# Output projection of an attention layer in three fp32r passes, its input turned ahead of the gates, one weight part rounded at the step's end

## The chip, the cores and the metric

The kernel runs on one core of a Trainium2 chip. The metric is the device time of one execution in microseconds (us). Engines in the profile: PE is TensorE (PEld its weight loads), DVE is VectorE, ACT is ScalarE, POOL is GpSimd, SP is SyncE.

## The reference

A layer over x of (2, 1024, 256), all in float32:

```python
x = x + xattn(layernorm(x), ctx)      # 16 heads of 16, 77 keys: softmax(q k^T / 4) v, then out @ w_o.T
x = x + ffn(layernorm(x))             # 8 experts of 256 -> 256 -> 256 (silu(x w1) * (x w3)) w2
                                      # top 2 of sigmoid(x gate_w) + bias, plus one shared expert
```

The change lies in `out @ w_o.T`, 2048 x 256 by 256 x 256.

## The kernel before

The 2048 tokens are 16 tiles of 128. The first half of the kernel is a loop of 16 steps in which every engine has its own written order, and the tiles are at different points of their way: step i does scores, maxima, exponentials and transposes of the probabilities for tile i, the queries of tile i+1, the values product (attended) and the output projection of tile i-1, the transpose of the normalised tile i-3 and the gates of tile i-4. Then comes an end of the stage, written out by hand, in which the last tiles are projected and routed and the shared expert begins, and then the expert stage: 39 tiles of rows gathered from lists in memory, beside the shared expert. Every engine waits by semaphores, and each runs its instructions strictly in their order.

A product in three passes (`product`, L981) splits both operands in a high part, rounded to fp32r by ScalarE, and a low part, the rest, which VectorE or GpSimd subtracts; it issues high x low, low x high and high x high. Scores and the experts' products are made so. The output projection (`projected`, L1064) is a plain f32 product of two contraction tiles (KT = 2), each 128 x 128 by 128 x 256; the trace shows two matmuls for each, four in all.

The way of one tile to its projection, as step i does it for tile i-1: `attended` on PE (L1046); `divided` on VectorE (L661) divides by the row sums and writes attn; `attn_transposed` on PE (L1059) turns it into a PSUM bank, between the first four and the other six transposes of the probabilities; ScalarE copies it (attn_t, in `copied`, L468), behind the logits and ahead of the three copies of the turned probabilities (`probs_out`); PE projects at the end of the step (L1069). `residual` (L645) adds it on VectorE in the next step, and from there come the second layernorm (GpSimd's powers in `norm_scale`, L392, ScalarE's `normed_rows`, L507), `normed_transposed` (L1073), `gates` (L1081), the routing on VectorE (`route_choice`, `route_masks`, `ranks_picked`, `placed`) and `scatter` on GpSimd (L400), two indirect DMAs a tile.

A step's order on PE: scores, attended, `peaks` (a transpose of the maxima), `shifted`, ranks in some steps, queries, gates, transposes of the probabilities with attn between them, normed_transposed, projected. On ScalarE: normed_rows, tokens_t, two weight parts, peaks, a third weight part, two exponentials, q_hi, logits, attn_t, three probs_out. On VectorE: maxima (L794), residual, ranks_picked in some steps (9, 13, 15), divided, query_low (q_lo, L671), small statistics, and the placing and choice of the routing.

The experts' weights come in 27 parts of 512 columns through four stages of SBUF (w_stage), three parts in each of the steps 2 to 8 and two in 9 to 11: SP loads a part once its stage is free, ScalarE rounds it (`high_parts`, L490), GpSimd subtracts (`low_part`, L409). wo is loaded by SP (L305) behind six tiles of x turned (768 KB) and ahead of those of resid. At the end of the stage VectorE runs, in this order, residual(14), masks, divided(15), ranks_picked, placed, shared_low(4), shared_low(5), hidden(0), route_choice, residual(15).

## Time and profile before

| | us |
|---|---|
| three runs: median | 296.95 |
| lowest, highest | 296.66, 297.79 |
| profiled execution, its own time | 297.13 |
| its span in the trace | 295.4 |
| PE busy | 280.3 |
| VectorE busy | 184.3 |
| ScalarE busy | 165.9 |
| GpSimd busy | 141.2 |

Times in the profile count from the first instruction. "Idle" of an instruction is its engine's time before it with nothing to do, followed by what ended it. Matmuls are pipelined: each lasts some 0.28 to 0.5 us in the trace but the next starts earlier, so what a matmul costs is the distance to the next start. Steps 1 to 15 lie between 18 and 134 us, the end of the stage between 134 and 159 us, the expert stage after 163 us.

### The profile page before, as it was taken

To read this page: it belongs to the slowest core of one execution; us is meant where nothing else is said; L and a number is where in the kernel's file an instruction comes from. 1 tells how busy PE (TensorE), PEld (TensorE's weight loads), DVE (VectorE), ACT (ScalarE), POOL (GpSimd) and SP (SyncE) were. 2 spreads that over 40 slices of the span, in tenths; PEclk is the share of its full clock that TensorE was granted. 3 is DMA by queue.
4 is the path that set the end of the run, shared out by engine and by line. 5 is a ranking of instruction groups with operands and counts; after the bars stand their busy time and mean duration, and the time that the engine had idled before them with its cause. 6 is when DMAs were issued, how large, how long until landed. Compare 5 with 4: busy or idle time off the path is not lost.

```text
span 295.4 us, 6574 instructions
## 1 busy us (share of the span) xinstructions
PE 280.3 (95%) x1995; PEld 246.3 (83%) x1995; DVE 184.3 (62%) x700; ACT 165.9 (56%) x405; POOL 141.2 (48%) x232
## 2 busy tenths in 40 slices
PE   8689999999999999999995899999999999999976
PEld 7478889888889889888774788888888888888865
DVE  0738655556665777867874476666666666653663
ACT  2146887788766665657432255666665555555421
POOL 8002976666668851677661013333333333333360
PEclk9999999999999999999999799999999999999998
DMA  7269733333341120212264223333333333211797
GB/s 235 22 129 390 255 107 110 104 97 91 103 125 40 36 75 1 75 73 76 92 187 102 78 58 108 109 110 108 103 105 103 109 110 101 83 55 53 264 365 244
DMA packets 27356, 35.37 MB, mean 120 GB/s; under 512 B 8155, under 2 KB 18651, under 8 KB 27323
## 3 DMA queue, kind: packets, MB, share of 16 engines
q1 hardware_dynamic: 20288, 24.30, 27.3%
q0 software_dynamic: 3408, 9.41, 9.1%
q10 hardware_dynamic: 3627, 1.25, 1.6%
q8 instruction: 18, 0.29, 0.5%
q14 instruction: 15, 0.12, 0.1%
HBM read 22.07 MB, written 12.87 MB: 118 GB/s over the span
## 4 chain that ended last, share of the span: by engine, by line
PE 87%; DMA 4%; DVE 3%; ACT 2%; issue 1%; POOL 1%; SPq 0%; DVEq 0%; POOLq 0%
PE psum L983 14%; PE psum L985 13%; PE psum L984 13%; PE psum L1053 12%; PE psum L989 9%; PE psum L1042 6%; PE psum L1007 5%; PE psum L1069 5%; PE psum L1036 2%; PE psum L1087 2%; DMA value_rows<-hid 1%; DMA lists<-rows,dest 1%; PE psum L1121 1%; POOL lists L405 1%; PE psum L1126 1%
## 5 line engine op out<-in xcount | busy, mean ns | idle before, releaser
L445 POOL DMA_INDIRECT results<-probs_t,place x39 | 37.3, 955 | 78.8 <-ACT probs_t L552 78.8
L1053 PEld LDWEIGHTS psum<-vals,probs_t 128*128 128x128 f32 x320 | 38.0, 192 | 3.4 <-issue 2.6
L414 POOL TENSOR_TENSOR w_lo<-w_stage,w_hi 128x256 fp32r<-128x256 f32 x54 | 37.8, 730 | 5.9 <-ACT w_hi L493 5.9
L1053 PE MATMUL psum<-vals,probs_t 128*128 128x51 f32 x320 | 39.8, 274 | 0.5 <-DVE vals L620 0.5
L794 DVE TENSOR_REDUCE row_max<-psum 128x16 f32<-128x1232 f32 x16 | 23.1, 1441 | 26.6 <-PE psum L985 26.6
L405 POOL DMA_INDIRECT lists<-rows,dest x32 | 31.5, 985 | 10.5 <-issue 7.6
L537 ACT ACTIVATE act_s<-psum,share 128x256 f32<-128x256 f32 x39 | 18.5, 475 | 31.9 <-PE psum L985 31.9
L847 DVE TENSOR_TENSOR h_lo<-psum,h_hi 128x256 fp32r<-128x256 f32 x55 | 23.3, 423 | 20.9 <-ACT h_hi L468 20.9
L983 PE MATMUL psum<-w_lo,x_hi 128*128 (+1 forms) x82 | 35.7, 435 | 0.0
L983 PE MATMUL psum<-w_lo,h_hi 128*128 (+1 forms) x110 | 32.0, 291 | 2.4 <-DVE h_lo L847 2.2
L985 PE MATMUL psum<-w_hi,x_hi 128*128 (+1 forms) x82 | 32.4, 395 | 0.0
L984 PE MATMUL psum<-w_hi,x_lo 128*128 (+1 forms) x82 | 32.2, 393 | 0.0
L985 PE MATMUL psum<-w_hi,h_hi 128*128 (+1 forms) x110 | 31.5, 287 | 0.0
L984 PE MATMUL psum<-w_hi,h_lo 128*128 (+1 forms) x110 | 31.4, 286 | 0.0
L843 DVE SCALAR_TENSOR_TENSOR hid<-psum,share,act_s 128x256 f32<-128x256 f32 x39 | 18.8, 483 | 14.3 <-ACT act_s L537 14.3
L983 PEld LDWEIGHTS psum<-w_lo,h_hi 128*128 128x128 f32 x110 | 21.2, 193 | 6.9 <-DVE h_lo L847 4.1
L468 ACT ACTIVATE h_hi<-psum 128x256 fp32r<-128x256 f32 x55 | 20.9, 379 | 9.9 <-PE psum L989 9.8
L389 POOL TENSOR_TENSOR rstd<-ve,minus_half 128x1 f32<-128x1 f32 x16 | 9.2, 574 | 35.3 <-DVE ve L643 35.3
L482 ACT ACTIVATE probs<-psum,rstd 128x616 f32<-128x616 f32 x32 | 23.0, 771 | 4.7 <-PE psum L1036 4.7
L1042 PE MATMUL psum<-ident,probs 128*128 128x128 f32 x160 | 23.3, 276 | 0.3 <-ACT probs L482 0.3
L552 ACT ACTIVATE probs_t<-psum,share 128x256 f32<-128x256 f32 x39 | 18.5, 475 | 8.6 <-PE psum L985 8.6
L984 PEld LDWEIGHTS psum<-w_hi,h_lo 128*128 128x128 f32 x110 | 21.2, 193 | 2.0
(169 smaller groups left out, 677.4 us busy)
## 6 DMA issues: line engine op xcount, KB each, us to landing
w_stage<-in_ffn SPq DMA_DIRECT2D x27, 256.0 KB, 2.8
probs<-lists SPq DMA_DIRECT2D x39, 131.0 KB, 2.1
w_hi<-results SPq DMA_DIRECT2D x6, 512.0 KB, 6.0
out_x<-resid SPq DMA_DIRECT2D x6, 256.0 KB, 3.0
lists<-pad_rows SPq DMA_DIRECT2D x9, 131.0 KB, 3.2
w_hi<-results SPq DMA_DIRECT2D x4, 256.0 KB, 9.8
x_t<-in_xt SPq DMA_DIRECT2D x1, 896.0 KB, 9.3
resid<-in_x SPq DMA_DIRECT2D x1, 896.0 KB, 11.3
```

Of the source, the lines that this page charges most:

```text
L405: pool.indirect_dma_start(lists, bass.IndirectOffsetOnAxis(ap=dest[:, n:n + 1], axis=0), rows[:, cols(slot, ROW)], None).then_inc(scat[slo ...
L414: pool.tensor_tensor(w_lo[:, to], w_stage[:, of], w_hi[:, to].bitcast(F32), ALU.subtract).then_inc(s["split_lo"], 1)
L445: pool.indirect_dma_start(results, bass.IndirectOffsetOnAxis(ap=place[:, j:j + 1], axis=0), y_rows[:, cols(par)], None).then_inc(b_out[par ...
L482: act.activation(v3(probs[:, cols(g, HALF_COLS)], 2), v3(psum[:, 2 * g * BANK:2 * (g + 1) * BANK], 2)[:, :, 0:BANK_COLS], ACT.Exp, scale=r ...
L794: dve.tensor_reduce(v3(row_max[:, :], 4)[:, :, 0:HEADS_PER_BANK], score_view, axis=AXX, op=ALU.max).then_inc(s["maxed"], 1)
L847: tt(h_lo[:, :], ht_b[:, 0:DIM], h_hi[:, :].bitcast(F32), ALU.subtract).then_inc(s["b_h_low"], 1)
L983: mm(to, ah, bl, start=start, stop=False, skip_group_check=not group)
L984: mm(to, al, bh, start=False, stop=False, skip_group_check=not group)
L985: return mm(to, ah, bh, start=False, stop=stop and group, skip_group_check=not group)
L989: last = pe.transpose(to[:, cols(kt, P)], source[:, cols(kt, P)], ident[:, :])
L1042: last = pe.transpose(bank[TURNED_BANK[c // 4]][:, cols(c % 4, P)], probs[:, cols(c, P)], ident[:, :])
L1053: last = mm(o_b[:, head_base(c) * HV:(head_base(c) + VHEADS) * HV], probs_t[:, cols(c, P)], vals[:, cols(batch * CHUNKS + c, VHEADS * HV)] ...
```

## The change

wo is loaded into the place that held wq (hence the wait for centred, after which wq is no longer read) and split: ScalarE rounds it to wo_hi at the head of step 1, GpSimd subtracts wo_lo. The turned attn is copied into h_hi (rounded) and VectorE makes h_lo (attended_low) behind query_low; `projected` calls `product`, six fp32r matmuls for four f32 ones. attn of a tile is written into that tile's columns of x_t. attn_transposed goes ahead of gates on PE, its copy ahead of logits on ScalarE, and the third weight part of a step from behind the peaks to the step's end. Small tiles share memory with others (mean_of with hid, th and its like with v_rows0).

```diff
--- before.py
+++ after.py
@@ -173,10 +173,11 @@
-    wq_c, wo = (sb(n, KT * DIM) for n in ("wq_c", "wo"))
-
-    attn_both = sb("attn_both", 2 * DIM)
-    wq, attn, attn_t = attn_both[:, :], attn_both[:, 0:DIM], attn_both[:, DIM:2 * DIM]
+    wq_c = sb("wq_c", KT * DIM)
+    wo_hi, wo_lo = sb("wo_hi", KT * DIM, F32R), sb("wo_lo", KT * DIM, F32R)
+
+    w_in_full = sb("w_in_full", KT * DIM)
+    wq = wo = w_in_full[:, :]
@@ -188,7 +189,6 @@
-    mean_of = sb("mean_of", P)
@@ -213,7 +213,8 @@
-    th, score, ranked, top8 = (sb(n, 4 * EXPERTS) for n in ("th", "score", "ranked", "top8"))
+
+    th, score, ranked, top8 = (v_rows0[:, cols(n, 4 * EXPERTS)] for n in range(4))
@@ -240,6 +241,8 @@
     v_raw = hid[0:KEYS, 0:BATCH * DIM]
+
+    mean_of = hid[:, 0:P]
@@ -302,7 +305,8 @@
             sp.dma_start(turned[:, 3:9, :], xt_tiles[:, 3:9, :]).then_inc(s["xt2_in"], 16)
-            sp.dma_start(wo[:, :], wot).then_inc(s["wo_in"], 16)
+            sp.wait_ge(s["centred"], 1)
+            sp.dma_start(wo, wot).then_inc(s["wo_in"], 16)
             sp.dma_start(resid_tiles[:, 3:9, :], x_tiles[:, 3:9, :]).then_inc(s["x2_in"], 16)
@@ -416,6 +420,11 @@
             query_scale(0)
             for i in range(TILES):
+                if i == 1:
+                    pool.wait_ge(s["wo_high"], 1)
+                    for kt in range(KT):
+                        pool.tensor_tensor(wo_lo[:, cols(kt)], wo[:, cols(kt)], wo_hi[:, cols(kt)].bitcast(F32),
+                                           ALU.subtract).then_inc(s["wo_low"], 1)
                 for t in SCATTERS.get(i, ()):
                     scatter(t)
@@ -558,6 +567,9 @@
             for i in range(TILES):
+                if i == 1:
+                    act.wait_ge(s["wo_in"], 16)
+                    act.activation(wo_hi[:, :], wo, ACT.Copy).then_inc(s["wo_high"], 1)
                 if live(i - 3):
                     normed_rows(i - 3)
@@ -566,18 +578,18 @@
                 peaks(i)
-                high_parts(parts_at(i)[2:])
                 exponentials(i, 0)
                 exponentials(i, 1)
                 if live(i + 1):
                     copied(q_hi[:, :], q_b[:, 0:DIM], "q_ps", i + 2, "q_high")
+                if live(i - 1):
+                    copied(h_hi[:, :], a_b[:, 0:DIM], "at_ps", i, "at_out")
                 if live(i - 4):
                     logits(i - 4)
-                if live(i - 1):
-                    copied(attn_t[:, :], a_b[:, 0:DIM], "at_ps", i, "at_out")
                 probs_out(i, 0)
                 probs_out(i, 1)
                 probs_out(i, 2)
+                high_parts(parts_at(i)[2:])
@@ -587,7 +599,7 @@
             normed_rows(TILES - 2)
-            copied(attn_t[:, :], a_b[:, 0:DIM], "at_ps", TILES, "at_out")
+            copied(h_hi[:, :], a_b[:, 0:DIM], "at_ps", TILES, "at_out")
             logits(TILES - 3)
@@ -663,8 +675,12 @@
                 dve.wait_ge(s["inv_done"], t + 1)
-                tt(v3(attn[:, :], HEADS), heads[:, :, 0:HD],
+                tt(v3(x_t[:, cols(t)], HEADS), heads[:, :, 0:HD],
                    row_inv[:, :].unsqueeze(2).to_broadcast([P, HEADS, HD]), ALU.mult).then_inc(s["normed"], 1)
+
+            def attended_low(t):
+                dve.wait_ge(s["at_out"], t + 1)
+                tt(h_lo[:, :], a_b[:, 0:DIM], h_hi[:, :].bitcast(F32), ALU.subtract).then_inc(s["at_low"], 1)
@@ -809,6 +825,9 @@
                     query_low(i + 1)
+                if live(i - 1):
+                    attended_low(i - 1)
+                if live(i + 1):
                     stats_mean(i + 1)
                     stats_variance(i + 1)
@@ -895,6 +914,7 @@
             placed(before)
+            attended_low(TILES - 1)
             shared_low(4)
             shared_low(5)
             hidden(0)
@@ -1059,15 +1079,15 @@
             def attn_transposed(t):
                 pe.wait_ge(s["normed"], t + 1)
                 need(pe, s["x1_done"], t)
-                transposed(a_b, attn).then_inc(s["at_ps"], 1)
+                transposed(a_b, x_t[:, cols(t)]).then_inc(s["at_ps"], 1)
 
             def projected(t):
                 if t == 0:
-                    pe.wait_ge(s["wo_in"], 16)
-                pe.wait_ge(s["at_out"], t + 1)
+                    pe.wait_ge(s["wo_low"], KT)
+                pe.wait_ge(s["at_low"], t + 1)
                 for kt in range(KT):
-                    last = mm(a_b[:, 0:DIM], attn_t[:, cols(kt, P)], wo[:, cols(kt)],
-                              start=kt == 0, stop=kt == KT - 1)
+                    last = product(a_b[:, 0:DIM], [v[:, cols(kt, P)] for v in (h_hi, h_lo)],
+                                   [v[:, cols(kt)] for v in (wo_hi, wo_lo)], start=kt == 0, stop=kt == KT - 1)
                 last.then_inc(s["o_ps"], 1)
@@ -1152,12 +1172,12 @@
                 if live(i + 1):
                     queries(i + 1)
+                if live(i - 1):
+                    attn_transposed(i - 1)
                 if live(i - 4):
                     gates(i - 4)
                 pe.wait_ge(s["exped"], 2 * i + 1)
                 probs_transposed(i, 0, 4)
-                if live(i - 1):
-                    attn_transposed(i - 1)
                 pe.wait_ge(s["exped"], 2 * i + 2)
```

## Rows read from the trace of the kernel before

**Rows 1.** The page, part 4: the chain that ended last, by engine

```profile
PE 87%; DMA 4%; DVE 3%; ACT 2%; issue 1%; POOL 1%; SPq 0%; DVEq 0%; POOLq 0%
```

**Rows 2.** The chain of waits, step 10: start, us, what

```profile
94.34 0.87 PE psum L1069 x4
```

**Rows 3.** Timeline, steps 9 and 10: start, us, engine, line, instruction [idle before]

```profile
84.12 0.42 DVE L666 TENSOR_TENSOR attn_both<-psum,row_inv 128x256 f32<-128x256 f32 x1
84.50 0.51 PE L1087 MATMUL psum<-gate,x_t 128*128 128x8 f32 x4
...
92.25 0.51 PE L1087 MATMUL psum<-gate,x_t 128*128 128x8 f32 x4
...
93.13 0.42 DVE L671 TENSOR_TENSOR q_lo<-psum,q_hi 128x256 fp32r<-128x256 f32 x1 [0.93 <-ACT q_hi L468]
...
93.51 0.38 ACT L468 ACTIVATE attn_both<-psum 128x256 f32<-128x256 f32 x1 [0.41 <-PE psum L989]
...
94.18 1.03 PE L1069 MATMUL psum<-wo,attn_both 128*128 128x256 f32 x4
```

**Rows 4.** Timeline, PE's weight loads before and after the scores of step 10

```profile
87.38 0.19 PEld L983 LDWEIGHTS psum<-k_lo,q_hi 64*128 64x128 f32 x2 [0.33 <-issue]
...
88.44 1.86 PEld L1053 LDWEIGHTS psum<-vals,probs_t 128*128 128x128 f32 x16 [0.18 <-issue]
```

**Rows 5.** Timeline, ScalarE, step 1

```profile
21.90 0.28 ACT L468 ACTIVATE peak_t<-psum 128x128 fp32r<-128x128 f32 x1 [3.62 <-PE psum L1028]
```

**Rows 6.** Timeline, PE, start of the expert stage

```profile
163.21 0.41 PE L989 MATMUL psum<-ident,probs 128*128 128x128 f32 x2 [3.76 <-DMA probs<-lists]
```

**Rows 7.** Timeline, SP's queue

```profile
18.74 0.43 SPq L305 DMA_DIRECT2D wo<-in_wo  x1
```

**Rows 8.** DMA issues: what, queue, count, KB each, median us to landing

```profile
resid<-in_x SPq DMA_DIRECT2D x1, 768.0 KB, 7.7
...
rows<-in_wk SPq DMA_DIRECT2D x1, 256.0 KB, 3.5
...
wo<-in_wo SPq DMA_DIRECT2D x1, 256.0 KB, 6.1
```

**Rows 9.** Groups by line and form: count, busy us, mean ns, idle before

```profile
L493 ACT ACTIVATE w_hi<-w_stage 128x512 fp32r<-128x512 f32 x27 | 16.3, 644 | 2.3 <-DMA w_stage<-in_ffn 2.3
```

**Rows 10.** Stretches: length, busy us of each engine, granted clock, DMA share, GB/s

```profile
10.10:13.50 3.40, 2.35 (x19) 1.45 (x16) 2.09 (x5) 0.60 (x1) 0.57 (x1) 1.00 0.13 13
283.20:286.60 3.40, 1.53 (x11) 1.29 (x11) 2.08 (x4) 0.77 (x2) 2.33 (x3) 1.00 1.05 386
286.60:290.00 3.40, 3.40 (x12) 2.88 (x11) 3.37 (x7) 0.00 (x0) 0.00 (x0) 0.50 0.90 305
163.74:167.15 3.41, 3.41 (x13) 2.93 (x12) 1.14 (x5) 0.68 (x2) 0.00 (x0) 0.50 0.44 120
```

**Rows 11.** Timeline, PE, expert stage: first of six product matmuls, what follows them

```profile
201.96 0.28 PE L983 MATMUL psum<-w_lo,h_hi 128*128 x1
...
202.66 0.38 PE L989 MATMUL psum<-ident,hid 128*128 128x128 f32 x2
```

**Rows 12.** Timeline, step 2, VectorE and PE

```profile
31.80 0.42 DVE L671 TENSOR_TENSOR q_lo<-psum,q_hi 128x256 fp32r<-128x256 f32 x1 [0.75 <-ACT q_hi L468]
...
32.26 1.10 PE L1069 MATMUL psum<-wo,attn_both 128*128 128x256 f32 x4
```

**Rows 13.** Timeline, step 15, VectorE and PE

```profile
130.88 0.42 DVE L666 TENSOR_TENSOR attn_both<-psum,row_inv 128x256 f32<-128x256 f32 x1
...
131.16 0.66 PE L1042 MATMUL psum<-ident,probs 128*128 128x128 f32 x4 [0.26 <-ACT probs L482]
```

**Rows 14.** Timeline, end of the stage, PE and VectorE

```profile
139.54 1.13 PE L1069 MATMUL psum<-wo,attn_both 128*128 128x256 f32 x4 [0.67 <-ACT attn_both L468]
...
140.71 0.42 DVE L648 TENSOR_TENSOR resid<-resid,psum 128x256 f32<-128x256 f32 x1
...
144.13 0.38 PE L989 MATMUL psum<-ident,rows 128*128 128x128 f32 x2
```

More of the change, by code:

```diff
@@ L263, in layer_kernel @@
         "w_in0 w_in1 w_in2 w_in3 split_hi split_lo "
-        "filled masked pads_done k_ps k_high k_low k_masked head_rows v_ps v_out v_stored v_in0 v_in1 v_done "
+        "filled masked pads_done k_ps k_high k_low k_masked head_rows v_ps v_out v_stored v_in0 v_in1 v_done wo_high wo_low "
         "mean_ps centred "
         "ln1_step rstd1_done q_ps q_high q_low s_ps maxed peak_ps peak_out shifted exped pt_ps pt_out "
-        "pv_ps inv_done normed at_ps at_out o_ps x1_done ln2_step rstd2_done xn2_done "
+        "pv_ps inv_done normed at_ps at_out at_low o_ps x1_done ln2_step rstd2_done xn2_done "
         "t2_ps t2_out gate_ps tanh_g route_step rank_ps rank_read place_step dest_done "
@@ L460, in _ @@
             act.dma_start(ctx_t, ctxt).then_inc(s["ctx_in"], 16)
-            act.dma_start(wq[:, :], wqt).then_inc(s["wq_in"], 16)
+            act.dma_start(wq, wqt).then_inc(s["wq_in"], 16)
             act.dma_start(wv, wvt).then_inc(s["wv_in"], 16)
@@ L779, in _ @@
             dve.wait_ge(s["mean_ps"], 1)
-            tt(v3(wq_c[:, :], KT), v3(wq[:, :], KT), a_b[:, 0:DIM].unsqueeze(1).to_broadcast([P, KT, DIM]),
+            tt(v3(wq_c[:, :], KT), v3(wq, KT), a_b[:, 0:DIM].unsqueeze(1).to_broadcast([P, KT, DIM]),
                ALU.subtract).then_inc(s["centred"], 1)
```

## Prediction, made before the change was built or run

> **What bounds the kernel now.** I read the page first: the chain that ended last is 87% PE [rows 1]. The reader should then ask whether the attention stage, where the change lies, is PE's too. The chain of waits inside that stage has the projection L1069 as a link of 0.87 us [rows 2], once in each step (one 128-token tile), and the steps are 7.75 us apart (gates at 84.50 and 92.25 [rows 3]). From 31 to 130 us PE has no wait longer than the 0.33 us of its weight loads before the score products [rows 4], the same in all these steps, so nothing but PE's own work sets the pace: a matmul saved there is time saved. Two places are not like this. At the start, ScalarE stands idle for 3.62 us until the maxima of tile 1 reach it [rows 5]; at the end of the stage the chain leaves PE for VectorE's routing, GpSimd's scatters and the landing of lists, after which PE waits 3.76 us [rows 6].
>
> I forecast against the profiled execution's own 297.13 us (span 295.4 and 1.7 around it). It stands 0.18 above the median 296.95, which I take off at the end. A measurement of this kernel can tell about 0.5%, 1.5 us, from no change.
>
> **1. The new wait at the start.** wo's load stays where it was in SP's queue: the wait put before it (centred) is met at 8.5 us and the load issues at 18.74 [rows 7]. It lands 6.1 us later, at 24.8 [rows 8]. Until now its first user was PE's projection of tile 0, which comes after the exponentials and transposes of step 1 and lost next to nothing to it. Now ScalarE waits for it at the head of step 1, and queued behind that wait is the copy of tile 1's peaks, which ran at 21.90; PE's shift waits for that copy, the exponentials for the shift, and everything after for them [rows 5]. ScalarE would start at 24.86, round 128x512 in 0.64 us (the row of the same form, L493 [rows 9]; the next instruction begins some 0.1 before its end), and copy the peaks at 25.4: **3.5 us** late. Nothing hides it: PE has only two chunks of attended(0) left. GpSimd's two subtractions for wo_lo end before tile 0's projection, which is itself 3.5 us later, and the scale behind them is not needed until the next step's exponentials. Bounds for the landing: 3.5 us after issue, as wk's load, gives 0.95 us of stall; 7.7, as the load of resid behind it, gives 5.1 [rows 8]. I take 6.1, the same load at the same place behind the same 768 KB.
>
> **2. The clock.** PE would idle some 3.5 us. After 3.76 us of idling the granted clock was 0.50 (1.2 GHz) from 163.74 to 167.15; it fell again from 286.6 to 290.0, PE having stood idle for over half of the time since 283.2, and it held after 10.1 to 13.5, where PE was busy 2.35 us [rows 6, 10]. A fall as long as those costs at most half of its 3.4 us, 1.7; part of it lies beside ScalarE's 1.44 us of exponentials or in the pause itself. I take **1.1**, with 0 and 1.7 as bounds.
>
> **3. The product itself.** Before: four f32 matmuls, 0.87 us on the chain [rows 2]. After: six fp32r ones of 256 columns. The same six in the expert stage run from 201.96 to the next operation at 202.66, 0.70 us [rows 11]. Gain 0.17 a step. The pause before the scores I leave alone: a like pause (0.18) follows the scores too [rows 4], where their 64-row tiles end, so it seems to belong to the tiles and not to the type. The Trainium skill (FP8 and Floating Point Precision, TensorE Precision Notes) says that true FP32 takes four passes through the array. By that count three passes would cost 0.65, a gain of 0.22 a step and 2.4 over eleven steps; the row of the same six matmuls gives 0.70, and I go by it.
>
> Whether the gain arrives hangs on h_hi and h_lo being ready. In step 10 PE's turning of attn moves from behind the first transposes to ahead of gates at 92.25; its input is ready some 0.4 before. ScalarE's idle 0.41 before its copy goes, the copy runs near 93.0 to 93.4, VectorE subtracts behind q_lo (93.13 to 93.56), 0.42 more, done near 93.9; PE reaches the product at 94.18 [rows 3]. So 0.25 us is over, and probs_t are out 0.3 earlier, behind PE in any case. Steps 4 to 14 gain 11 x 0.17 = **-1.85**.
> Steps 1 to 3 have no gates, so PE arrives sooner. Step 2: q_lo runs 31.80 to 32.22, the subtraction ends near 32.57, PE was there at 32.26 [rows 12]: 0.35 lost, plus 0.1 for a weight load no longer hidden, less the gain. Step 1 is alike, step 3 has 0.1 of wait: together **+0.5**.
> In steps 9 and 13, where ranks are picked first, the quotient ends at 84.54 while PE would turn it at 84.50 [rows 3], and the exposed weight load comes on top: 0.2 each, **+0.4**.
>
> **4. Step 15.** It has no queries to cover the quotient (130.88 to 131.30). PE now stands at it before gates, which ended before PE's wait for the exponentials and the first transposes at 131.16 [rows 13]. Turning (two transposes at 0.11) and gates (some 0.4) then push these to 131.95. With the turn gone from its old place, the product starts 0.5 later and is 0.17 shorter: **+0.35**.
>
> **5. The end of the stage.** VectorE's subtraction for tile 15 waits for ScalarE's copy, the one that PE waited 0.67 us for until 139.54. Queued behind it are two shared_low, hidden(0) (0.4 us each, as q_lo's 0.42 [rows 3]) and route_choice, which had filled the 1.0 us up to residual(15) at 140.71; all had run in free time. The subtraction ends at 139.95, the others at 141.9 (two of them overlap their neighbours by 0.1), residual starts 1.2 us late. Through GpSimd's scale and ScalarE's rows this reaches PE's turning of tile 15, before at 144.13 [rows 14], now near 144.8 (PE itself would be there 0.3 late): **+0.7**. From there the chain to ranks, dest and the last four scatters is unbroken. GpSimd stood waiting for the last dest as it was, so its own later start is absorbed.
>
> **6. At nothing.** The third part's rounding moves behind probs_t. Before, it stood beside PE's shift, for which ScalarE waits anyway (the exponentials start as long after the maxima in steps of three parts as in steps of two), so it hid; now it lies in ScalarE's idle time before the next peaks. GpSimd's half of it and the reload of its stage come later too, with four stages in hand and a step of three parts. If that cover went, normed_rows would be late by under a us once. The aliases (th in v_rows0, mean_of in hid) move no instruction.
>
> **Sum:** 3.5 + 1.1 - 1.85 + 0.5 + 0.4 + 0.35 + 0.7 = +4.7. 297.13 + 4.7 = 301.8, and 0.2 less against the median: **301.6 us**, 1.6% slower.
>
> **Rivals.**
> (a) The clock holds, all else as forecast: 300.5. For it: the clock held through the smaller idle times at the start. Against: this one is nearly as long as the 3.76 us after which it fell. Chance 0.16.
> (b) Not slower: the weights are there in time. Place: ScalarE's wait in step 1; price 3.5 + 1.1; it decides with the landing before about 22.6, from where the stall is under 1.35 and the clock holds. All that is left is +0.1: 297.0. For it: wk's load took 3.5 us. Against: 768 KB stand ahead and the DMA engines are nearly full. Chance 0.08.
> (c) The pause before the scores is the price of following f32, and goes with it: 0.2 x 14 = 2.8 less, 298.8. The equal pause after the scores speaks against. Chance 0.08.
> (d) The halves are late in every step, not only the first three: by 0.15 in steps 4 to 14, and the gain of 0.17 unmade, eleven times, +3.5: 305.1. Only if ScalarE's copy stays behind the logits; the order says otherwise. Chance 0.05.
> (e) b and c together: 294.2, faster. Chance 0.03.
> (f) The third part does not hide and delays the stages of weights, half a us a step in seven steps, 305.1. Chance 0.02.
> The forecast itself holds 0.58; its own bounds (landing a us either way, clock 0 to 1.7) reach from 299.8 to 303.2.
>
> **Range** 298.9 to 303.4: it takes in a and the forecast's bounds and the edge of c. Slower by over 0.5% (above 298.4): 0.58 + 0.16 + 0.08 + 0.05 + 0.02, less a little of c, 0.86. Within: 0.10. Faster: 0.04.
>
> **What would show it.** ScalarE: wo_hi starting at 24.9 after an idle time ended by the DMA wo, peak_t of step 1 at 25.4 for 21.90. Granted clock of 0.5 for a stretch that begins between 24 and 27. Steps 4 to 14 at 7.58 apart for 7.75, a third part's w_hi after probs_t. PE waiting for h_lo in steps 1, 2, 3 and for the quotient in steps 9, 13, 15. In the tail residual(15) 1.2 us later against the projection of tile 14. The forecast is wrong if the first pause is under 2 us, or if the steps shorten by more than 0.3.

## The result, and the profile after

The changed kernel took 303.7 us (median of 9 runs, 301.2 to 305.24) beside 296.8 for the kernel before (median of 10, 296.07 to 297.79): ratio 1.0222, 95% interval 1.019 to 1.0254. It is slower, as forecast, but by 6.9 us where 4.7 were forecast, and the median lies 0.3 above the range's end of 303.4; the interval of the ratio, 302.6 to 304.5 us on the forecast's 296.95, reaches over that end. The profiled execution took 304.48, span 302.7. In the page's chain PE's share fell from 87% to 76%: time moved from PE's work into waits. (Here and below, ratios leave out runs over 1.5% above the fastest of their kernel and medians do not, so for x1, x8, x11 and x13, whose times spread by more than that, the ratio speaks for the lower 9 of 12, 6 of 10, 3 of 6 and 2 of 6 runs and the profile is of one of the others.)

```profile
PE 76%; DMA 9%; DVE 6%; issue 2%; SPq 2%; ACT 2%; POOL 2%; POOLq 0%
```

The best ruler is the start of VectorE's maxima (row_max), one in each step; each number is that start in the two profiled executions:

| stretch | before | after | difference |
|---|---|---|---|
| up to the maxima of step 1 | 19.59 | 19.11 | -0.48 |
| step 1 to 2 | 7.81 | 11.82 | +4.01 |
| step 2 to 3 | 7.06 | 9.70 | +2.64 |
| step 3 to 4 | 7.39 | 7.48 | +0.09 |
| step 4 to 15 | 85.66 | 84.43 | -1.23 |
| step 15 to the last scatter | 28.18 | 30.71 | +2.53 |
| last scatter to the span's end | 139.67 | 139.49 | -0.18 |

The sum is +7.38, the difference of the spans. The -0.48 is itself a sum: the maxima of step 0 came 1.14 sooner in this execution (11.36 for 12.50), and the step behind them took 0.66 longer, with a stretch of half clock from 14.9 on. That stretch is not the change's doing: x7 and x9 have it too (from 14.5 and 15.1), and x2, x3 and x4, with the same code up to there, have none. Here is the timeline of steps 1 and 2 after, ScalarE, VectorE, GpSimd and PE:

```profile
17.56 0.43 SPq L309 DMA_DIRECT2D w_in_full<-in_wo  x1
...
22.44 0.63 ACT L572 ACTIVATE wo_hi<-w_in_full 128x512 fp32r<-128x512 f32 x1 [4.61 <-DMA w_in_full<-in_wo]
22.98 0.26 ACT L477 ACTIVATE peak_t<-psum 128x128 fp32r<-128x128 f32 x1
...
23.29 0.42 PE L1056 MATMUL psum<-of_head,peak_t 32*128 32x308 f32 x4 [1.79 <-ACT peak_t L477]
...
26.83 1.20 ACT L502 ACTIVATE w_hi<-w_stage 128x512 fp32r<-128x512 f32 x2
27.58 3.40 POOL L418 TENSOR_TENSOR w_lo<-w_stage,w_hi 128x256 fp32r<-128x256 f32 x4 [0.26 <-ACT w_hi L502]
...
28.01 2.39 DVE L630 TENSOR_TENSOR vals<-act_s,val_mask 128x160 f32<-128x160 f32 x3
...
30.32 0.71 DVE L632 COPY vals<-val_mask 128x30 f32<-128x30 f32 x1
30.93 1.43 DVE L810 TENSOR_REDUCE row_max<-psum 128x16 f32<-128x1232 f32 x1
...
32.41 0.48 PE L1048 MATMUL psum<-ident,row_max 128*128 128x128 f32 x1 [2.08 <-DVE row_max L810]
```

There are two waits of PE, not one. The first (1.79 us) is the one forecast: ScalarE waits for wo, and peak_t comes 3.87 us after the maxima of tile 1 (19.11) where it came 2.31 after them before (19.59, 21.90 [rows 5]); so it is 1.6 late. The second (2.08 us) was not forecast. VectorE's values(1), three multiplies that put the second batch's values behind the head mask, ran at 28.01, beside GpSimd's first subtractions for the expert weights (27.58 to 30.98). The same place in the kernel before, VectorE, ScalarE and GpSimd:

```profile
26.61 0.79 DVE L618 TENSOR_TENSOR vals<-act_s,val_mask 128x160 f32<-128x160 f32 x3
...
27.32 0.18 DVE L620 COPY vals<-val_mask 128x30 f32<-128x30 f32 x1
...
27.65 1.30 ACT L493 ACTIVATE w_hi<-w_stage 128x512 fp32r<-128x512 f32 x2 [1.58 <-DMA w_stage<-in_ffn]
28.36 2.80 POOL L414 TENSOR_TENSOR w_lo<-w_stage,w_hi 128x256 fp32r<-128x256 f32 x4 [2.42 <-ACT w_hi L493]
```

There the multiplies are over before GpSimd starts, because ScalarE stands idle for the first part of the weights and rounds it only at 27.65. In the changed kernel that part has landed by the time ScalarE, held up by wo, comes to it: it rounds at 26.83 without a wait, GpSimd starts 0.43 before VectorE instead of 1.75 behind it, and the three multiplies last 2.39 and the copy 0.71.

Next, the four longest stretches at the lower clock, and then the stretches ahead of the second and the third of them (columns as in [rows 10]):

```profile
14.90:18.30 3.40, 3.05 (x16) 2.68 (x17) 1.41 (x7) 2.36 (x5) 0.55 (x1) 0.50 0.54 55
31.90:38.80 6.90, 6.39 (x31) 6.02 (x32) 3.72 (x13) 3.53 (x7) 1.29 (x3) 0.51 0.16 51
137.80:141.20 3.40, 3.40 (x19) 3.40 (x17) 2.00 (x14) 3.34 (x6) 2.00 (x2) 0.50 0.13 43
171.90:175.30 3.40, 3.40 (x14) 3.01 (x13) 1.40 (x6) 0.45 (x2) 0.00 (x0) 0.50 0.48 118
```
```profile
28.50:31.90 3.40, 1.83 (x16) 1.70 (x16) 3.40 (x5) 0.00 (x0) 2.48 (x4) 1.00 1.03 348
134.40:137.80 3.40, 2.49 (x26) 2.14 (x25) 2.08 (x11) 2.36 (x6) 2.33 (x4) 0.99 0.29 106
```

The granted clock is 0.5 (1.2 GHz) for 6.8 us in steps 2 and 3, behind a stretch in which PE was busy 1.83 of 3.40 us, and once more in step 15. It held through the first pause. The kernel before has its first fall at 163.74 [rows 10].

In the middle the product does what it should. Timeline of PE, step 11: first of the six matmuls, last of them, and the scores behind them:

```profile
99.63 0.37 PE L1003 MATMUL psum<-wo_lo,h_hi 128*128 128x256 f32 x1
...
100.31 0.28 PE L1005 MATMUL psum<-wo_hi,h_hi 128*128 128x256 f32 x1
...
100.52 0.42 PE L1003 MATMUL psum<-k_lo,q_hi 64*128 64x308 f32 x2
```

The product and the pause behind it take 0.89 us (99.63 to 100.52); the pause of about 0.2 before the scores is still there. Steps are 7.60 to 7.65 apart for 7.75 to 7.78; those from 9 to 10 and from 13 to 14 are 7.88 and 7.91 for 7.85 and 7.90. Lastly the tail, PE and VectorE:

```profile
136.38 0.44 PE L1009 MATMUL psum<-ident,x_t 128*128 128x128 f32 x2 [0.91 <-DVE x_t L678]
...
138.79 0.56 PE L1003 MATMUL psum<-wo_lo,h_hi 128*128 128x256 f32 x1
...
146.39 0.42 DVE L683 TENSOR_TENSOR h_lo<-psum,h_hi 128x256 fp32r<-128x256 f32 x1 [1.84 <-ACT h_hi L477]
...
146.87 0.39 PE L1003 MATMUL psum<-wo_lo,h_hi 128*128 128x256 f32 x1 [1.13 <-DVE h_lo L683]
...
148.70 0.40 DVE L660 TENSOR_TENSOR resid<-resid,psum 128x256 f32<-128x256 f32 x1
```

PE waits for the quotient in step 15 and for h_lo of the last tile, as the forecast said. residual(15), the last line, starts 9.91 us after the projection of tile 14 (138.79) where it was 7.95 before (132.76 to 140.71): 1.96 later for the 1.2 forecast, with 3.4 us of half clock in between.

### The profile page after: what moved, and what is told of

It reads as the page before. It is cut to its first block, busy times and chain, and to the rows that moved or that the text cites. A ratio compares the mean times of both kernels' runs of the same rounds, so it can differ in the third digit from the quotient of the medians.

```text
span 302.7 us, 6657 instructions
## 1 busy us (share of the span) xinstructions
PE 281.5 (93%) x2027; PEld 250.9 (83%) x2027; DVE 192.0 (63%) x716; ACT 166.6 (55%) x406; POOL 143.7 (47%) x234
## 4 chain that ended last, share of the span: by engine, by line
PE 76%; DMA 9%; DVE 6%; issue 2%; SPq 2%; ACT 2%; POOL 2%; POOLq 0%
PE psum L1003 13%; PE psum L1005 12%; PE psum L1004 12%; PE psum L1073 11%; PE psum L1009 8%; PE psum L1062 6%; PE psum L1027 5%; DMA w_hi<-results 3%; PE psum L1056 2%; PE psum L1107 2%; DMA w_in_full<-in_wo 2%; DMA lists<-rows,dest 1%; DMA value_rows<-hid 1%; DMA results<-probs_t,place 1%; SPq L341 1%
## 5 line engine op out<-in xcount | busy, mean ns | idle before, releaser
L1073 PEld LDWEIGHTS psum<-vals,probs_t 128*128 128x128 f32 x320 | 38.9, 197 | 2.9 <-issue 2.9
L1073 PE MATMUL psum<-vals,probs_t 128*128 128x51 f32 x320 | 40.7, 277 | 0.0
L477 ACT ACTIVATE h_hi<-psum 128x256 fp32r<-128x256 f32 x71 | 27.1, 381 | 9.8 <-PE psum L1009 9.7
L477 ACT ACTIVATE probs_t<-psum 128x512 f32<-128x512 f32 (+1 forms) x48 | 22.2, 530 | 3.4 <-PE psum L1062 2.3
## 6 DMA issues: line engine op xcount, KB each, us to landing
x_t<-in_xt SPq DMA_DIRECT2D x1, 896.0 KB, 10.2
```

The source lines that it names most:

```text
L477: act.activation(to, source, ACT.Copy).then_inc(s[done], 1)
L1073: last = mm(o_b[:, head_base(c) * HV:(head_base(c) + VHEADS) * HV], probs_t[:, cols(c, P)], vals[:, cols(batch * CHUNKS + c, VHEADS * HV)] ...
```

## The experiments

My theory: the loss starts with ScalarE's wait for wo, which costs its own length, moves values(1) beside GpSimd, and lets the clock fall; the rest is the quotient's waits. The rivals: the wait costs its own length alone; the splitting itself is slow; the losses of the tail are their own. Three columns tell them apart: how late peak_t of step 1 is against 2.31 us behind the maxima; maxima 1 to maxima 3 (14.88 us before); maxima 15 to the last scatter (28.18 before). They come from each kernel's one profiled execution; "before" is the median beside which it was timed.

| kernel | median (range) | before | ratio, 95% | peak_t late | maxima 1 to 3 | tail |
|---|---|---|---|---|---|---|
| the change | 303.7 (301.2 to 305.24) | 296.8 | 1.0222 (1.019 to 1.0254) | 1.6 | 21.52 | 30.71 |
| x1, load first | 298.56 (297.29 to 305.69) | 295.98 | 1.0081 (1.0046 to 1.0115) | 1.5 | 18.77 | 31.93 |
| x2, values alone | 304.22 (302.46 to 305.37) | 295.98 | 1.0268 (1.0184 to 1.0351) | 3.5 | 20.34 | 30.93 |
| x3, keep clock | 303.44 (302.45 to 303.79) | 295.98 | 1.0246 (1.0173 to 1.032) | 3.1 | 20.65 | 30.92 |
| x4, tail later | 302.56 (301.19 to 303.2) | 295.98 | 1.021 (1.0135 to 1.0285) | 3.5 | 20.57 | 30.52 |
| x10, load early | 302.93 (301.4 to 303.41) | 296.28 | 1.0214 (1.0179 to 1.0249) | 0.0 | 18.43 | 30.66 |
| x11, x10, tail and turn | 301.86 (298.06 to 303.76) | 296.28 | 1.0106 (1.0055 to 1.0157) | 1.8 | 19.40 | 29.05 |
| x6, third part only | 297.04 (295.72 to 299.92) | 296.28 | 1.0024 (0.9992 to 1.0055) | 0.0 | 14.88 | 28.44 |
| x8, beside | 299.08 (294.75 to 301.12) | 296.28 | 1.0036 (0.9997 to 1.0075) | 0.0 | 16.98 | 29.81 |
| x13, wait only | 303.6 (298.61 to 304.43) | 297.35 | 1.012 (1.0052 to 1.0187) | 3.1 | 20.38 | 30.07 |
| x7, turn late | 302.92 (300.46 to 304.08) | 297.35 | 1.0197 (1.016 to 1.0235) | 1.6 | 18.12 | 29.32 |
| x9, all moves | 300.15 (297.39 to 302.08) | 297.35 | 1.007 (1.003 to 1.011) | -0.3 | 15.18 | 29.00 |
| x14, start and holds | 297.77 (297.46 to 300.47) | 297.35 | 1.0035 (1.0009 to 1.006) | 0.0 | 15.44 | 29.69 |

**x1: wo's load ahead of x turned.** SP issues it before the 768 KB instead of behind them.

```diff
+            sp.wait_ge(s["centred"], 1)
+            sp.dma_start(wo, wot).then_inc(s["wo_in"], 16)
             sp.dma_start(turned[:, 3:9, :], xt_tiles[:, 3:9, :]).then_inc(s["xt2_in"], 16)
-            sp.wait_ge(s["centred"], 1)
-            sp.dma_start(wo, wot).then_inc(s["wo_in"], 16)
```

> The changed kernel with the load of wo issued ahead of the 768 KB of x turned. Theory A (several costs): wo lands some 3.5 us after its issue, near 20, ScalarE has rounded it before the peaks of tile 1 arrive near 21, so its wait costs nothing; VectorE's masking of the second batch's values (three multiplies in step 1 to 2) stays slow as long as GpSimd's first subtractions of weights run beside it. 1.8 us less than the changed kernel, plus up to 1.7 if the granted clock no longer falls early: 300 to 302 us. Rival B (the wait for wo is the whole cost at the start, the slow multiplies are its consequence): 5 to 6 us less, near 298. Rival C (the load is no faster in front, the engines of the DMA being full): no difference, 303.7.

Nine of its twelve runs lie from 297.3 to 300.3, two thirds of the loss gone by one line moved. Its profile fell on one of the others (303.82): wo landed 4.5 us after its issue at 18.45, peak_t was 1.5 late all the same, and values(1) took 1.32 with its copy 0.71. The load's place counts, then, but it does not settle the start.

**x2: GpSimd's first subtraction held until values(1) is done.**

```diff
+                if i == SPLIT_FROM:
+                    pool.wait_ge(s["v_done"], 2 * (VHEADS + 1))
                 for n in parts[:2]:
                     low_part(n)
```

> The changed kernel with GpSimd holding its first subtraction of expert weights until VectorE has masked the second batch's values. Theory A (VectorE and GpSimd slow one another where both read two operands of SBUF): the three multiplies take 0.8 us together again for 2.39, the copy behind them 0.2 for 0.71, PE's wait of 2.08 us for the maxima of tile 2 goes, 2.1 us less and up to 3.4 more where the clock no longer falls at 32: 299 to 302 us. Rival B (the multiplies are slow because the DMA of act_s or the transfers that fill SBUF are in the way): they stay at 2.4 us and the time at 303.7.

Timeline of x2, ScalarE, PE, VectorE and GpSimd:

```profile
24.55 0.26 ACT L479 ACTIVATE peak_t<-psum 128x128 fp32r<-128x128 f32 x1
...
24.86 0.63 PE L1058 MATMUL psum<-of_head,peak_t 32*128 32x308 f32 x4 [3.46 <-ACT peak_t L479]
...
30.56 0.79 DVE L632 TENSOR_TENSOR vals<-act_s,val_mask 128x160 f32<-128x160 f32 x3
31.26 0.18 DVE L634 COPY vals<-val_mask 128x30 f32<-128x30 f32 x1
...
31.53 2.78 POOL L418 TENSOR_TENSOR w_lo<-w_stage,w_hi 128x256 fp32r<-128x256 f32 x4 [1.65 <-ACT w_hi L504]
```

Apart from GpSimd the multiplies are back at 0.79 and the copy at 0.18. The hold is not what parted them, though: in this execution ScalarE's own rounding of the weights came only at 30.37, and in x4, with the same stall and no hold, the multiplies took 0.79 and only the copy 0.76. That the neighbour slows them is shown better by x8, and by x10 beside x14. And the time did not get better. In this execution wo landed 6.0 us after its issue, peak_t was 3.5 us late, exactly the stall that was forecast, and the clock fell from 22.6 to 29.4. One cost went and the other grew.

**x3: PE kept busy in both pauses** with nine idle f32 products (18 matmuls in the trace) in each, extra work whose result is unused.

```diff
+                if i == 2:
+                    for _ in range(9):
+                        mm(r_b[:, 0:P], ident[:, :], ident[:, :])
                 peaks(i)
                 if live(i - 1):
                     attended(i - 1, VALUE_SPLIT, CHUNKS)
+                if i == 1:
+                    for _ in range(9):
+                        mm(r_b[:, 0:P], ident[:, :], ident[:, :])
                 shifted(i)
```

> The changed kernel with 18 matmuls of ident by ident into a bank that nobody reads, nine in each of the two pauses of PE in steps 1 and 2 (work added, no result of it used). Theory A (the pauses cost the clock besides their own length): no half clock from 32 to 39, that is 2.5 to 3 us less than the changed kernel, near 301; the pauses themselves stay. Rival B (the clock costs nothing there, as PE waits for others at that point): 303.7 or a little more.

No clock of 0.5 before 136 us, and step 2 to 3 takes 7.28 us where the change took 9.70: that +2.4 was the clock. The whole is no faster, since here the stall was 3.1 us, values(1) 2.39 again, and the idle products stand in PE's queue.

**x4: attended_low(15) behind the shared expert's work** at the end of the stage.

```diff
-            attended_low(TILES - 1)
             shared_low(4)
             shared_low(5)
             hidden(0)
+            attended_low(TILES - 1)
```

> The changed kernel with VectorE's subtraction for tile 15 behind shared_low(4), shared_low(5) and hidden(0) in place of ahead of them. Theory A (what is queued behind that wait for ScalarE's copy costs 0.7 us through residual(15)): residual(15) comes 1.0 us sooner against the last steps, 0.5 to 0.7 us less: 303.1. Rival B (the end of the stage is slow through the clock at 137.8 alone): no difference that can be told, 303.7.

The tail is 30.52 for 30.71, and with the same line moved between x7 and x9 it is 29.00 for 29.32. The change's own order took 30.93, 30.92 and 30.66 in x2, x3 and x10, so single profiles of it differ by as much as the move gives: at most 0.1 to 0.4 us hang on that order, less than the 0.7 I had put down for the end of the stage.

**x10: wo loaded at about 7 us into the place of wk**, which makes the wait disappear. ScalarE's first normed rows also wait for GpSimd's wo_lo, here and in x11 and x14.

```diff
-    wq = wo = w_in_full[:, :]
+    wq, wo = w_in_full[:, :], wk
...
+            sp.wait_ge(s["k_ps"], 1)
+            sp.dma_start(wo, wot).then_inc(s["wo_in"], 16)
...
+                if i == 3:
+                    act.wait_ge(s["wo_low"], KT)
```

> The changed kernel with wo loaded by SP right after k_ps (about 7 us, some 10 us before x turned) into the place of wk, which is no longer read then; nothing else is moved but ScalarE's first normed row of step 3's stage, which waits for GpSimd's second half of wo. Theory A (the new wait of ScalarE for wo is the root: it costs its own length, pushes values(1) beside GpSimd's first w_lo, and leaves PE idle so that the clock falls): no idle time of ScalarE ended by wo in step 1, peak_t within 0.3 us of row_max, values(1) at 0.8 us for one, no granted clock of 0.5 between 20 and 45 us; what is left is -11 x 0.15 for the product, +0.5 in steps 1 to 3, +0.4 in steps 9 and 13, +0.35 in step 15 and +0.7 at the end of the stage, that is +0.3, and up to 1.5 more if the clock falls in step 15 for the wait there: 297.1 to 298.6 beside a kernel before of 296.8. Theory B (values(1) is slow and the clock low for another reason, such as the two halves' work itself): the stall goes but values(1) stays at 2.4 us and the clock falls once: 300 to 302. Theory C (moving the load early delays x turned and the first steps by its 256 KB): maxima of tile 0 later by 0.7 us or more, 298 to 299.5.

Missed: 302.93. The stall is gone (peak_t 2.30 after the maxima), but the collision has only moved. Timeline of x10, VectorE's values(0) and GpSimd's wo_lo:

```profile
18.67 1.86 DVE L632 TENSOR_TENSOR vals<-v_rows,val_mask 128x160 f32<-128x160 f32 x3 [1.21 <-DMA v_rows<-value_rows]
18.67 1.67 POOL L426 TENSOR_TENSOR wo_lo<-rows,wo_hi 128x256 fp32r<-128x256 f32 x2 [0.57 <-ACT wo_hi L572]
...
20.68 1.99 PE L1075 MATMUL psum<-vals,probs_t 128*128 128x51 f32 x16 [1.62 <-DVE vals L634]
```

ScalarE finds wo there and rounds at once, GpSimd's two subtractions begin with the multiplies of values(0), which take 1.86 for 0.80, PE waits 1.62 us for them (0.48 before), the maxima of tile 1 come at 20.53 for 19.59, which the table's column of maxima 1 to 3 leaves out, and the clock falls at 23.4; values(1) then comes late too (1.32, copy 0.71), and the clock falls again at 33.7. The wait for wo is thus one way to set this off, not the only one.

**x11: x10 with the tail of x4 and the turn of x7.**

> The same, and two more orders written by hand: attended_low of tile 15 behind shared_low and hidden(0) on VectorE, and PE's turning of attn later in steps 9 and 13 (behind gates) and in step 15 (behind the first transposes). Theory A: each of the three waits that the first profile of the changed kernel shows is real time of PE or VectorE and goes: 0.4 in steps 9 and 13, 0.35 in step 15 and up to 0.7 at the end of the stage, 1.0 to 1.5 us below the kernel with the early load alone; 295.5 to 297 beside a before of 296.8, so at best 1 us faster than before. Theory B (the end of the stage is bound by another chain, as the single look at attended_low alone moved the last scatter by only 0.2): 0.4 to 0.6 below the early load alone. Steps 9 to 10 and 13 to 14 should be 7.65 apart for 7.88 in both.

Steps 9 to 10 and 13 to 14 take 7.71 and 7.72 for 7.89 in x10, and the tail 29.05 for 30.66, with no half clock in it where x10 had 3.4 us, so the expected 1 to 1.5 us less (and more) is there behind step 9. The start went as in x10 and worse, with 10.2 us at half clock from 20.7, and peak_t late by that.

**x6: the third part's rounding moved alone**, in the kernel before.

```diff
                 peaks(i)
-                high_parts(parts_at(i)[2:])
...
                 probs_out(i, 2)
+                high_parts(parts_at(i)[2:])
```

> The kernel before with one part of the change alone: the third weight part of a step is rounded by ScalarE at the step's end, not at its start. Theory A (it fills idle time at either place): step distances equal to before within 0.03 us, time equal within 0.5%, ratio 0.997 to 1.003. Rival (at the start it had covered nothing and at the end it delays GpSimd's half, the stage's reload and so normed_rows): 0.3 to 0.5 us in each of the seven steps of three parts, 299 to 300.5. Rival the other way (it had held up the exponentials): 0.1 to 0.3 less a step, 295 to 296.

No difference: the steps are 7.75 to 7.78 apart, 1 to 3 14.88, 1.0024 (0.9992 to 1.0055).

**x8: four GpSimd subtractions put beside values(1)** in the kernel before; added work, its result unused.

```diff
+                if i == 1:
+                    pool.wait_ge(s["wo_in"], 16)
+                    pool.wait_ge(s["k_masked"], 8)
+                    for n in range(4):
+                        to = (x2_hi, x2_lo)[n // 2][:, cols(n % 2)]
+                        pool.tensor_tensor(to, wo[:, 0:DIM], wo[:, DIM:], ALU.subtract).then_inc(s["beside"], 1)
...
+                if i == 8:
+                    act.wait_ge(s["beside"], 4)
```

> The kernel before with four more subtractions on GpSimd, 128x512 each, reading wo in step 1 just when VectorE begins values(1); their results are not used, so this adds work and takes none away. Theory A (values(1) is slow because it runs beside GpSimd's subtractions, whatever the tile is): VectorE's three multiplies of values(1) take 1.5 to 2.4 us in all or each up to three times their 0.8 before, the copy behind them 0.7 for 0.2, PE waits about 2 us for row_max of tile 2; before + 1.5 to 2.5 us, and up to 1.7 more where the clock falls behind the pause. Theory B (their slowness in the changed kernel comes from the late start, the halves or the DMA traffic at 27 us): values(1) stays at 0.8, time within 0.3%.

The four are of 128x256 each, not 128x512. Timeline of x8, VectorE and GpSimd:

```profile
26.19 0.79 DVE L626 TENSOR_TENSOR vals<-act_s,val_mask 128x160 f32<-128x160 f32 x3
26.43 1.87 POOL L424 TENSOR_TENSOR x_hi<-wo 128x256 fp32r<-128x256 f32 x2 [8.47 <-DVE k_lo L633]
26.90 0.75 DVE L628 COPY vals<-val_mask 128x30 f32<-128x30 f32 x1
```

Half right. GpSimd started 0.24 us after VectorE. The multiplies kept their 0.79, GpSimd's first two took 1.87 where the next two took 1.42, and the copy behind took 0.75 for 0.18. Maxima of tile 2 came 0.58 later (8.39 for 7.81), not 2; the clock fell at 30.0, and step 2 to 3 took 8.60 for 7.06. The ratio, of the lower six of ten runs, is 1.0036 (0.9997 to 1.0075); the median of all is 2.8 us above the kernel before. So who is late depends on who starts first. The Trainium skill (SBUF — State Buffer, SBUF: two separate sides) states that a VectorE instruction with two SBUF inputs and a GpSimd one that reads SBUF exclude each other for the whole instruction, the later one blocked. By that rule each of the three multiplies in the changed kernel waits for a GpSimd subtraction that began before it, and the rows here agree: 2.39 for 0.79 there, GpSimd's 0.45 of delay here.

**x13: the wait alone**, in the kernel before: nothing is split, the product stays f32.

```diff
             for i in range(TILES):
+                if i == 1:
+                    act.wait_ge(s["wo_in"], 16)
```

> The kernel before with one thing added: ScalarE waits for wo at the head of step 1, as in the changed kernel; the product stays f32 in one pass and nothing is rounded. Theory A (the wait starts the whole loss at the start, and what follows it is VectorE's values(1) falling beside GpSimd's first w_lo, and the clock): wo landed 4.5 to 6.1 us after its issue in the profiles so far, so here between 23.2 and 24.9, and peak_t of step 1 comes then, 1.3 to 3.0 us late (its rounding of 0.64 is not here); values(1) moves from 26.6 to 28 or later, where w_lo begins at 28.4, and takes over 1.2 for 0.8 in all or in part; granted clock of 0.5 for one stretch before 35 us; step 15 and the tail as before. Before + 2.5 to 6 us: ratio 1.008 to 1.020. Theory B (the wait alone is worth its own length): ratio 1.004 to 1.010 with steps 2 to 3 at 7.06. Theory C (a margin in the start absorbs it): within 0.3%.

This is the run that says most: one wait added to the old kernel, and five of six runs are at 302.6 to 304.4, where the whole change is; the sixth is at 298.6. That wait alone costs as much as the change is in part chance, since the change's gain in the middle is not in it, and the ratio of 1.012 rests on the two lowest runs. Timeline of x13, then its stretches:

```profile
25.17 0.28 ACT L468 ACTIVATE peak_t<-psum 128x128 fp32r<-128x128 f32 x1 [6.71 <-DMA wo<-in_wo]
...
30.76 0.79 DVE L620 TENSOR_TENSOR vals<-act_s,val_mask 128x160 f32<-128x160 f32 x3
...
31.77 2.80 POOL L414 TENSOR_TENSOR w_lo<-w_stage,w_hi 128x256 fp32r<-128x256 f32 x4 [1.69 <-ACT w_hi L493]
...
32.92 1.44 DVE L796 TENSOR_REDUCE row_max<-psum 128x16 f32<-128x1232 f32 x1 [1.27 <-PE psum L987]
```
```profile
20.80:24.20 3.40, 1.62 (x15) 1.49 (x14) 1.42 (x4) 0.00 (x0) 0.00 (x0) 1.00 0.97 348
24.20:31.00 6.80, 5.50 (x26) 5.14 (x27) 2.38 (x9) 3.65 (x8) 0.71 (x1) 0.50 1.04 394
133.50:136.90 3.40, 3.13 (x32) 2.78 (x31) 2.99 (x9) 1.11 (x3) 2.77 (x4) 1.00 0.25 93
136.90:140.30 3.40, 3.40 (x15) 3.38 (x16) 1.58 (x14) 2.50 (x7) 2.43 (x4) 0.50 0.22 79
```

wo landed 6.3 us after its issue, peak_t was 3.1 late, PE idle for about half of 20.8 to 24.2, then 6.8 us at half clock. VectorE waits for PE's scores before the maxima of tile 2, so the second part of the loss is the clock here; values(1) did not meet GpSimd, theory A's middle link, since ScalarE came to the weights only at 31.07, and the loss is nearly as large without it (5.5 us by maxima 3, 6.65 in the change). The rival that a wait costs its own length falls: 3.1 became 5.5. The tail lost 1.9 as well, in code that is the old kernel's, where no loss had been expected.

**x7: PE's turning of attn later** in steps 9, 13 and 15 of the changed kernel.

```diff
-                if live(i - 1):
+                late = i in (9, 13, 15)
+                if live(i - 1) and not late:
                     attn_transposed(i - 1)
                 if live(i - 4):
                     gates(i - 4)
+                if late and i < 15:
+                    attn_transposed(i - 1)
                 pe.wait_ge(s["exped"], 2 * i + 1)
                 probs_transposed(i, 0, 4)
+                if i == 15:
+                    attn_transposed(i - 1)
```

> The changed kernel with PE's turning of attn placed later in three steps only: behind gates in 9 and 13, behind the first transposes in 15; the start is left as it is. Theory A (PE stands still for the quotient in steps 9, 13 and 15, and the waits of step 15 together bring the clock down once more before the routing): steps 9 to 10 and 13 to 14 at 7.71 for 7.88, no granted clock of 0.5 between 130 and 150 us, maxima of step 15 to last scatter 29.0 to 29.4 for 30.7, in all 1.5 to 2.0 us less than the changed kernel: 301.5 to 302 where that is 303.7. Rival (the end of the stage is bound by ScalarE and VectorE, the turning is only a symptom): 0.35 less from steps 9 and 13 alone, 303.3.

Steps 9 to 10 and 13 to 14 are 7.69 and 7.72 for 7.88 and 7.91: the 0.2 each for the quotient is shown. The tail is 29.32 for 30.71, with no clock of 0.5 in it; but since this fall also comes in kernels with the old tail (x8, x13), the 1.4 us can't be put down to the turning. The median is 0.75 us nearer to before than the change was, by the ratios, which is no more than the intervals allow to be chance.

Its start teaches something more. The code there is the change's, the load landed 4.9 us after its issue in both, and peak_t was 1.6 late in both; yet maxima 1 to 3 took 18.12, 3.24 over before, where the change lost 6.65. Here the clock fell at 24.8, right behind the first pause, and for 3.4 us. ScalarE came to the weights at 27.72, GpSimd started 0.38 behind VectorE, values(1) took 1.33, and no second fall followed. The same stall in the same code thus cost twice as much in one execution as in the other.

**x9: load first, x2's hold, x4's and x7's orders together.**

> The changed kernel with five moves and no less work: wo's load ahead of the 768 KB of x turned, GpSimd's first low part held until values(1) is done, attended_low of tile 15 behind hidden(0), and the turning late in 9, 13 and 15. Theory A (losses of the change are all in the start and in the quotient's waits): the load ahead alone stood at 298.6 beside 296.0; less 0.9 for values(1) and its copy and 1.5 to 2.0 for the turning gives 295.7 to 296.2 where before is 296.3, ratio 0.996 to 1.000. Rival (the early clock falls belong to any order of this start): 298 to 300.

Two groups, 297.4 to 298.3 (five runs) and 300.2 to 302.1 (seven). In the profiled one, of the lower group, wo landed 3.0 us after its issue, in time, values(1) at 0.79, maxima 1 to 3 15.18. The expected 295.7 to 296.2 was missed by 1.4 in that run, of which 1.05 is that the kernel before stood at 297.35 this time and not at 296.3; its profile has 6.8 us at half clock from 161.9 where the kernel before has 3.4, and 3.4 more at 15.1. Over all runs 1.007 (1.003 to 1.011) misses the expected 0.996 to 1.000; why there are two groups is not known, as only the lower has a profile.

**x14: x10's load, both holds, x4's and x7's orders.** The hold that is new:

```diff
                 if i == 1:
                     pool.wait_ge(s["wo_high"], 1)
+                    pool.wait_ge(s["v_done"], VHEADS + 1)
```

> The same with wo loaded at about 7 us into the place of wk, and GpSimd's subtractions for wo held until values(0) is done, as they ran beside it in the kernel with the early load alone (values(0) 1.86 for 0.80, maxima of tile 1 at 20.5 for 19.6). Theory A: values(0) and values(1) back at 0.8, no wait of ScalarE for wo, steps 0 to 4 within 0.5 us of before, no fall of the clock before 150 us that the kernel before does not have; eleven steps 0.15 shorter give -1.65, steps 1 to 3 +0.4, the end of the stage +0.3 to +0.7: 295 to 296 where before is 296.3, ratio 0.995 to 0.999. Rival (PE's shorter product makes its pauses in steps 1 to 3 longer and the clock falls at the start whatever is done about the load): 298 or more, with 0.5 granted between 15 and 40 us.

Timeline of x14, VectorE, GpSimd and ScalarE:

```profile
18.99 0.80 DVE L635 TENSOR_TENSOR vals<-v_rows,val_mask 128x160 f32<-128x160 f32 x3 [1.02 <-DMA v_rows<-value_rows]
...
20.03 1.43 POOL L427 TENSOR_TENSOR wo_lo<-rows,wo_hi 128x256 fp32r<-128x256 f32 x2 [1.44 <-DVE vals L637]
...
22.09 0.28 ACT L480 ACTIVATE peak_t<-psum 128x128 fp32r<-128x128 f32 x1 [3.00 <-PE psum L1053]
...
27.14 0.79 DVE L635 TENSOR_TENSOR vals<-act_s,val_mask 128x160 f32<-128x160 f32 x3
```

Between x10 and x14 lie the two holds and the orders of x4 and x7, and 302.93 became 297.77, with no fall of the clock before 129 us. values(0) is at 0.80 for 1.86 with GpSimd held behind it, which is the clean test of that collision, and maxima 1 to 3 take 15.44 for 18.43: most of what was lost at the start came back once no VectorE multiply met GpSimd and ScalarE did not wait. All the arithmetic of the change is in it, so the rival that the splitting itself is slow falls. It is still 0.35% slower than before (1.0009 to 1.006), where 0.995 to 0.999 was expected, and it has a fall at 129.8 that was not; no version beat the old kernel.

## Why the forecast was right in sign and short in size

- **Part 1, the wait for wo: right place and mechanism, size depends on the execution.** 3.5 was forecast, 1.6 measured in the change's profile, and 3.5, 3.1, 3.5 in those of x2, x3 and x4, where the same load landed 5.7 to 6.0 us after its issue instead of 4.9.
- **What part 1 missed: who runs beside whom later.** It said that everything after the exponentials is as much later. One thing was not: the landing of the weights, which had held ScalarE's rounding, and with it GpSimd's subtractions, behind values(1). With ScalarE late the weights were there first, and GpSimd, 1.75 us behind values(1) before, began 0.43 ahead of it. Measured: 2.39 for 0.79 and 0.71 for 0.18, 2.1 us together; 1.1 in x7, and 0 to 0.6 in x2, x4 and x13, where a longer stall and an early half clock made ScalarE later still. This is the failed step.
- **Part 2, the clock: mis-sized.** 1.1 with a bound of 1.7 was forecast for the start, from a fall of 3.4 us that begins between 24 and 27. In the change's profile it came at 31.9, behind the second pause, and for 6.8 us; step 2 to 3 alone lost 2.64, of which x3 gave back 2.4 by keeping PE busy. With 1.6, 2.1 and 2.4 the stall, the collision and the clock come to 6.1 of the start's 6.65, and h_lo's lateness to about the rest; the forecast had 4.6 for the stall and the clock and 0.5 for h_lo. In x1 and x7, with a stall of 1.5 and 1.6, the fall was of 3.4 us at 24.2 and 24.8, as forecast; with the stall of 3.1 to 3.5 that the forecast had in mind (x2, x4, x13) it was of 6.8 us and began between 22.6 and 24.2, and x13, which has nothing else in its start, lost 2.4 beyond its stall.
- **Part 3, the product.** 0.15 a step for 0.17. The Trainium skill (FP8 and Floating Point Precision, TensorE Precision Notes) states four passes for true FP32, and the estimate by that count was 0.22. With 0.15 measured the trace does not agree with it, and the row of the expert stage's product was the nearer guide. The pause before the scores stayed, so rival (c) is out. h_lo late in steps 1 to 3: +0.5 forecast; x9 and x14, free of the stall, have +0.30 and +0.56 over maxima 1 to 3. Steps 9 and 13: 7.88 and 7.91 lack the gain, and x7 gets it back; +0.4 forecast, about 0.4 measured.
- **Parts 4 and 5, step 15 and the end of the stage.** +1.05 forecast, +2.53 measured. Kernels whose tail had no half clock give +1.14 (x7), +0.87 (x11) and +0.82 (x9), with some of the orders changed; the tail of the old kernel with a fall in it lost 1.63 (x8) and 1.89 (x13), but in x14, with the orders of x9, a fall cost only 0.7 (29.69 for 29.00). So by estimate some 1 us is the change's own and up to 1.5 the clock. The 0.7 for attended_low(15) looks too high: moving it gave 0.1 to 0.4.
- **Part 6, the third part at nothing:** shown by x6.
- **Rival (b)**, the weights there in time: x14 is that case with the collisions taken out, 297.8 for the forecast's 297.0. But x10 shows that weights in time are not enough, so the rival's price was incomplete as well.
- **A slip in the bounds:** a landing one us sooner and no fall of the clock give 301.6 - 1.0 - 1.1 = 299.5, not 299.8; nothing hangs on it.

The net in the middle is small, 1.23 us over eleven steps; one wait at the start, worth 1.6 to 3.5 by itself, drew a contention and a fall of the clock behind it and made the kernel clearly slower. Without it (x9, x14) the change is worth nothing or a little less than nothing. The direction came from the mechanism that was forecast. That the number came as near as it did is partly luck: the stall in the change's profile was 1.9 shorter than forecast, and a collision that the forecast did not have and a longer fall more than filled the gap.

What stays open: why the clock falls near 130 to 141 us in nine of the thirteen kernels other than the old one, with PE nearly full ahead of it in some, and whether a loss at the start has a part in it; why the same stall brought a short fall at once in x7 and a long one later in the change; and how much of x1's two groups is the landing of the load.

## What to carry to other kernels

When a change delays an engine, list not only who waits for it, but what will run at the same time as its shifted work. A DMA's landing stays where it is: where it had held one engine behind another's work, it no longer does once everything else is later, and the two can meet. A stall of 1.6 to 3.5 us cost 1.6 to some 4 times its length here, with what came behind it (5.5 for 3.5 in x2, 6.65 for 1.6 in the change), so a small gain per step should not be bought with a new wait at the start. Before pricing a load as "there before it is needed", look at its landing in more than one execution.

## What the runs showed of the hardware that was not expected

- Landing of the same 256 KB load behind 768 KB took 4.9, 4.9, 5.7, 5.9, 6.0, 6.0, 6.1, 6.3 and 6.4 us after its issue in nine profiles (the change, x7, x3, x6, x2, x4, before, x13, x8); 3.0 and 4.5 ahead of the 768 KB (x9, x1); and 2.5 to 2.6 us when it was issued at about 7 us (x10, x11, x14).
- A VectorE copy of 128x30 took 0.71 to 0.76 us for 0.18 whenever GpSimd's subtractions ran beside it (the change, x1, x3, x4, x7, x8, x10, x11).
- The granted clock was 0.5 right behind a stretch in which PE was busy throughout. Stretches of x14:

```profile
126.40:129.80 3.40, 3.40 (x35) 2.95 (x31) 2.71 (x8) 0.54 (x2) 2.48 (x4) 1.00 0.22 79
129.80:133.20 3.40, 3.28 (x16) 3.18 (x16) 1.46 (x8) 2.43 (x6) 1.56 (x3) 0.50 0.22 79
```

And x7 kept the full clock after 140.8 though PE was busy only 2.79 of the 3.40 us before. So not every fall can be read off the pause just ahead of it; what else brings it down no run here tells.
